# Attention over 4096 positions: the product with the values in two column halves, its sums in four column quarters, and the side work in one list of items

### What does this kernel compute?

```python
# attention (8 heads of 256, keys and values through a latent of rank 64)
q = (x @ Wq.T).reshape(b, t, N_HEADS, HEAD_DIM)
kv_latent = x @ Wkv_down.T
k = (kv_latent @ Wk_up.T).reshape(b, t, N_HEADS, HEAD_DIM)
v = (kv_latent @ Wv_up.T).reshape(b, t, N_HEADS, HEAD_DIM)
attn = jax.nn.softmax(jnp.einsum('bqhd,bkhd->bhqk', q, k) * scale, axis=-1)
out = jnp.einsum('bhqk,bkhd->bqhd', attn, v)
# spectral norm, for each of W_A, W_B, W_C: 10 times, then sigma
v = W.T @ u; v = v / (jnp.linalg.norm(v) + 1e-12)
u = W @ v;   u = u / (jnp.linalg.norm(u) + 1e-12)
# recurrence
h = h @ A.T + xb_t
```

### What was edited?

- The product of a tile is two matmuls with 64 weight columns, one for each head, into the two column halves of the array (output partitions 0-63 and 64-127). The sums are made for two tiles at a time: four matmuls with 32 columns of ones, into the four column quarters. Once per sweep a matmul with SEL adds the quarters and spreads them (item "n"); VectorE then takes the reciprocal of 128x512 in four pieces and makes one multiplication, where it had two reciprocals and two multiplications of 64x512.
- All side work is one list of items, each in one half of the buffer FB, evacuated in order: "v" (the product of Wo and Wv_up, 8 items, now within the attention), "s" (half a power-iteration step), "g", "n" and "u" (a unit). An item of matmuls issues 2 per tile, so a unit of 8 takes 4 tiles; a unit of transposes takes 2 tiles, 4 in each.
- The steps of W_A run first, one in 22 tiles, then those of W_B and W_C. 24 units are put between the steps of W_A, the others start at tile 254 on.
- The square root of the bound is an exp of half a log on ScalarE, not a power on GpSimd.

```diff
-                t.matmul(psB[:, 0:512], LAv[:, kt, 64:192], p[:, 0:512], start=(kt == 0), stop=(kt == NKT - 1))
-                t.matmul(psB[:, 512:1024], LAv[:, kt, 0:128], p[:, 512:1024], start=(kt == 0),
-                         stop=(kt == NKT - 1)).then_inc(S["at_pv"], 1)
+                for a in range(2):
+                    ins = t.matmul(psB[a * 64:(a + 1) * 64, 0:512], LAv[:, kt, :], p[:, a * 512:(a + 1) * 512],
+                                   start=(kt == 0), stop=(kt == NKT - 1))
+                if kt % 2:
+                    for j in range(4):
+                        o = ((n - 1) % 4 + j // 2) * 1024 + (j % 2) * 512
+                        ins = t.matmul(psB[j * 32:(j + 1) * 32, 512:1024], ONC[:], PT[:, o:o + 512],
+                                       start=(kt == 1), stop=(kt == NKT - 1))
+                ins.then_inc(S["at_pv"], 1)
...
-                if unit is not None:
-                    for _ in range(3 if uq < 6 else 2):
-                        pe_unit(t, unit, uq)
-                        uq += 1
-                    if uq == 8:
-                        unit = None
-                if n < N:
+                if n in IT_OF:
+                    x, q = IT_OF[n], 0
+                if x is not None:
+                    for _ in range(4 if IT[x][1] == "u" and IT[x][2] % 24 >= 16 else 2):
+                        if x is not None and pe_item(t, x, q):
+                            x = None
+                        q += 1
+                if n < NTL:
                     emit_PV(n)
...
-            g.wait_ge(S["bd_v"], 40 + 2)
-            g.tensor_tensor(negC[:], negC[:], halfv[:], ALU.pow).then_inc(S["bd_r"], 1)
...
+            s.wait_ge(S["bd_v"], 42)
+            s.activation(negC[:], negC[:], AF.Ln, bias=epsv[:]).then_inc(S["bd_r"], 1)
+            s.wait_ge(S["bd_r"], 1)
+            s.activation(negC[:], negC[:], AF.Exp, scale=0.5).then_inc(S["bd_r"], 1)
...
-                    s.wait_ge(S["at_pv"], n - 3)
+                    s.wait_ge(S["at_pv"], n - 3 + (n + 1) % 2)
...
+        def pe_item(t, x, q):
+
+            kind, a, h = IT[x][1:]
+            if q == 0 and x >= 2:
+                t.wait_ge(S["fb_v"], x - 1)
...
+            elif kind == "n":
+
+                t.wait_ge(S["at_oc"], a + 1)
+                ins = t.matmul(fb(x), SEL[:], OC[:, 512:1024], start=True, stop=True)
+                last = True
...
+        def dve_norm(v, s, j):
+
+            x = X_OF["n", s, 0]
+            if j == 0:
+                v.wait_ge(S["fb_v"], x + 1)
+            if j < 4:
+                v.reciprocal(ORC[:, j * 128:(j + 1) * 128], OC[:, 512 + j * 128:640 + j * 128]).then_inc(S["at_ov"], 1)
+            else:
+                v.wait_ge(S["at_ov"], NOV * s + 4)
+                v.tensor_tensor(OTp[:, s * 512:(s + 1) * 512], OC[:, 0:512], ORC[:, 0:512], ALU.mult).then_inc(S["at_ov"], 1)
```

More of the change, by code:

```diff
@@ L87, in build_nc @@
         isg2 = isig[:, 6:7]
+        isg4 = isig[:, 7:8]
         uf = [sbt(f"uf{w}", [128, 8]) for w in range(3)]
@@ L149, in build_nc @@
         N_CST_POOL = 4
+        NCN = 13
         SUF = BIG2.bitcast(F32)
@@ L249, in build_nc @@
         latT = WA[:, 0:4096]
-        LA = WA[:, 4096:10240]
-        LAv = LA.rearrange("p (k c) -> p k c", c=192)
+        LAv = WA[:, 4096:6144].rearrange("p (k c) -> p k c", c=64)
+        ONC = WA[:, 6144:6176]
+        SEL = WA.bitcast(F32)[:, 3200:3328]
         WQP = WA[:, 10240:15360]
@@ L318, in pool_front @@
             g.memset(ub[1], 0.03125).then_inc(S["sp_i"], 1)
-            g.wait_ge(S["vo_p"], 8)
+            g.dma_start(out=f8(WN[0]), in_=dram8(I["wa"])).then_inc(S["sn_ld0"], 16)
+            g.dma_start(out=f8(WN[1]), in_=dram8(I["waT"])).then_inc(S["t1_ld"], 16)
+            g.dma_start(out=f8(WN[2]), in_=dram8(I["wb"])).then_inc(S["sn_ld1"], 16)
+            g.wait_ge(S["fb_p"], 8)
             g.memset(ub[2], 0.03125).then_inc(S["sp_i"], 1)
-            for w in range(3):
-                g.dma_start(out=f8(WN[w]), in_=dram8(I[WNAMES[w]])).then_inc(S[f"sn_ld{w}"], 16)
         def dve_stats(v, j):
@@ L480, in pe_front @@
                     pe_proj(t, PROJ[j])
[L482 to L496, removed]
         def dve_front(v):
@@ L509, in dve_front @@
             v.tensor_scalar(negC[:], negC[:], lmx[:, 8:9], None, ALU.mult).then_inc(S["bd_v"], 1)
-            v.wait_ge(S["bd_r"], 1)
+            v.wait_ge(S["bd_r"], 2)
             v.tensor_scalar(negC[:], negC[:], -0.0625 * 1.01, -1.0, ALU.mult, ALU.add).then_inc(S["bd_v"], 1)
-            for g in range(8):
-                v.wait_ge(S["vo_p"], g + 1)
-                v.tensor_copy(WVO[:, g * 512:(g + 1) * 512], psB[:, (g % 2) * 512:(g % 2 + 1) * 512]).then_inc(S["vo_v"], 1)
         def act_front(s):
-            s.wait_ge(S["cn_g"], 9)
+            s.wait_ge(S["cn_g"], NCN)
             for j in range(18):
@@ L534, in build_nc @@
         NST = 32
+        NTL = NST * NKT
         NIT = 11
-        WNAMES = ("wa", "wb", "wc")
+        NOV = 5
         WN = [BIG1[:, w * 8192:(w + 1) * 8192] for w in range(3)]
+        WSP = [WN[0], WN[2], WN[2]]
         PT = BIG1[:, 24576:28672]
@@ L545, in build_nc @@
         FB_b = psB_b[:, 2048:4096]
-        SLOTS_SP = [(k, w) for k in range(NIT) for w in range(2)] + [(k, 2) for k in range(NIT)]
-        SLOT_N = [32 * k + 1 + 11 * w for k in range(NIT) for w in range(2)] + [352 + 22 * k for k in range(NIT)]
+        SLOTS_SP = [(k, w) for w in range(3) for k in range(NIT)]
         NSLOT = len(SLOTS_SP)
-        SLOT_OF = {n: i for i, n in enumerate(SLOT_N)}
-        SIG_N = 364
+        A_AT, A_STEP = 20, 22
+        SIG_AT = 254
+        BC_AT = [264 + 31 * k for k in range(NIT)] + [626 + 30 * k for k in range(NIT)]
         XP = [WN[0], WN[1], SCR.bitcast(BF16)[:, 0:8192], SCB[:, 0:8192]]
@@ L558, in build_nc @@
         NUNIT = 24 * NLEV - 8
[L560 to L566, removed]
-            return out
-        UNIT_N = unit_starts()
-        UNIT_OF = {n: u for u, n in enumerate(UNIT_N)}
-        POW_ST = {3: m16_d, 4: m32_d, 5: m64_d, 6: m128_d, 7: m256_d}
+        POW_ST = {3: m16_d, 4: m32_d, 5: m64_d, 6: m128_d, 7: m256_d}
@@ new lines, in item_tiles, with items, put @@
+        def item_tiles(kind, a):
+            if kind in "gn":
+                return 1
+            return 2 if kind == "v" or (kind == "u" and a % 24 >= 16) else 4
+        def items():
+            out = [(1 + 2 * g, "v", g, 0) for g in range(8)]
+            free, u, bc, g1 = 17, 0, 0, False
+            def put(n, kind, a, h=0):
+                out.append((n, kind, a, h))
+                return n + item_tiles(kind, a)
+            sums = 0
+            while u < NUNIT or bc < 2 * NIT or sums < NST:
+                n = free
+                k = (n - A_AT) // A_STEP
+                if sums < NST and n >= 32 * (sums + 1) + 2:
+                    free = put(n, "n", sums)
+                    sums += 1
+                elif n >= A_AT and k < NIT and ("s", k) not in [(i[1], i[2]) for i in out]:
+                    free = put(put(n, "s", k, 0), "s", k, 1)
+                elif n < SIG_AT:
+                    if u < 24 and n >= A_AT + A_STEP and (n + 4 - A_AT) // A_STEP == k:
+                        free = put(n, "u", u)
+                        u += 1
+                    else:
+                        free = n + 1
+                elif not g1:
+                    free = put(n, "g", 0)
+                    g1 = True
+                    free += 6
+                elif bc < 2 * NIT and n >= BC_AT[bc]:
+                    free = put(put(n, "s", NIT + bc, 0), "s", NIT + bc, 1)
+                    bc += 1
+                elif bc == NIT and ("g", 1) not in [(i[1], i[2]) for i in out] and n >= BC_AT[NIT - 1] + 16:
+                    free = put(n, "g", 1)
+                elif u < NUNIT:
+                    if u % 24 == 0 and free == out[-1][0] + item_tiles(*out[-1][1:3]) and out[-1][1] == "u":
+                        n += 2
+                    free = put(n, "u", u)
+                    u += 1
+                else:
+                    free = n + 1
+            return out
@@ new lines, in build_nc @@
+        IT = items()
+        NX = len(IT)
+        X_OF = {i[1:]: x for x, i in enumerate(IT)}
+        XU_LAST = X_OF["u", NUNIT - 1, 0]
+        IT_OF = {i[0]: x for x, i in enumerate(IT)}
+        E_OF = {i[0] + item_tiles(i[1], i[2]) + 1: x for x, i in enumerate(IT)}
+        V_AT = [IT[X_OF["s", i, 1]][0] + 5 for i in range(NSLOT)]
+        D_OF = {V_AT[i] + 1 + c: (i, c) for i in range(NSLOT) if SLOTS_SP[i][0] < NIT - 1 for c in range(8)}
+        U_OF = {V_AT[i] + (10 if SLOTS_SP[i][0] < NIT - 1 else 1): i for i in range(NSLOT)}
@@ L573, in lev_in @@
+        G_OF = {IT[X_OF["g", w, 0]][0] + 5: w for w in range(2)}
+        N_OF = {IT[X_OF["n", s, 0]][0] + 4 + 2 * j: (s, j) for s in range(NST) for j in range(5)}
+        assert IT[-1][0] <= NTL + 8 and XU_LAST < NX
         def lev_in(l):
@@ L577, in lev_out @@
```

(187 more changed lines are left out.)

107 lines of the change are left out of this document (30 added, 77 removed).

### What did one profiled run look like?

How to read it: one execution, slowest core, us unless ns; L and a number is a source line. 1 busy time by engine, 2 the same in 40 slices (tenths; PEclk the granted TensorE clock), 3 DMA queues, 4 the chain that set the end, 5 groups by cost and what they waited for, 6 DMA issues and landing times.

```text
span 2957.2 us, 44855 instructions; the slowest of 8 cores (2943.4 to 2957.2 us)
## 1 busy us (share of the span) xinstructions
PE 2314.3 (78%) x14272; PEld 1097.9 (37%) x14448; DVE 1536.4 (52%) x3075; ACT 1734.7 (59%) x2010; POOL 231.0 (8%) x263
## 2 busy tenths in 40 slices
PE   1555699999888898988898884687888778888884
PEld 1322122222222222322232221465665566555552
DVE  3343399998656553332333323655555412666665
ACT  2323399999866676767776763566666502444442
POOL 2121200000000000000000000111111000110100
PEclk9776799999999998999999996898999888888885
DMA  8511500000100010000000015333333260434432
GB/s 154 124 43 36 86 1 1 1 1 1 29 1 1 1 29 2 1 29 1 29 29 1 29 36 107 96 91 101 93 95 100 72 186 16 125 100 120 101 114 72
DMA packets 60489, 166.66 MB, mean 56 GB/s; under 512 B 11367, under 2 KB 12392, under 8 KB 60264
## 3 DMA queue, kind: packets, MB, share of 16 engines
q0 software_dynamic: 31216, 68.60, 13.0%
q1 hardware_dynamic: 29048, 95.18, 9.0%
HBM read 144.28 MB, written 44.04 MB: 64 GB/s over the span
## 4 chain that ended last, share of the span: by engine, by line
PE 54%; DVE 22%; issue 13%; ACT 7%; DMA 2%; DVEq 1%; POOL 0%; ACTq 0%; another core or an unknown queue 0%; SPq 0%; POOLq 0%
PE psA L652 8%; PE psB L622 8%; PE psB L664 6%; PE psB L663 6%; PE psB L601 5%; PE psB L1367 4%; PE psA L1675 3%; PE psA L412 3%; DVE SCR L735 2%; DVE SCR L734 2%; DVE BIG L1297 2%; PE psB L1650 2%; DVE SCR L1130 2%; DVE SCR L1301 1%; DMA SCR<-x 1%
## 5 line engine op out<-in xcount | busy, mean ns | idle before, releaser
L701 ACT ACTIVATE BIG<-psA,negC 128x1024 bf16<-128x1024 f32 x1024 | 1099.4, 1121 | 382.0 <-PE psA L652 381.3
L652 PE MATMUL psA<-BIG,WA 64*128 64x512 bf16 x2048 | 406.2, 392 | 17.8 <-ACT BIG L701 1.6
L663 PE MATMUL psB<-BIG,WA 128*128 128x512 bf16 x970 | 378.2, 390 | 28.0 <-DVE SCR L732 27.0
L664 PE MATMUL psB<-BIG,WA 128*128 128x512 bf16 x1006 | 389.5, 387 | 5.8 <-issue 3.1
L652 PEld LDWEIGHTS psA<-BIG,WA 64*128 64x128 bf16 x2048 | 103.9, 93 | 470.5 <-issue 470.5
L1039 ACT ACTIVATE SCB<-SCR 128x1024 bf16<-128x1024 f32 x96 | 101.2, 1054 | 148.8 <-DVE SCR L1130 102.0
L1658 ACT ACTIVATE WA<-psB,isig 128x512 bf16<-128x512 f32 x64 | 43.7, 683 | 230.3 <-PE psB L1650 230.3
L622 PE MATMUL psB<-BIG 128*128 128x512 bf16 x499 | 146.3, 395 | 33.7 <-DVE SCB L790 13.6
L622 PE MATMUL psB<-SCB,SCR 128*128 128x512 bf16 x495 | 145.6, 396 | 30.9 <-DVE BIG L790 25.2
L663 PEld LDWEIGHTS psB<-BIG,WA 128*128 128x128 bf16 x1024 | 101.6, 99 | 167.4 <-issue 100.8
L1367 PE MATMUL psB<-BIG 128*128 128x256 bf16 x1024 | 151.2, 312 | 14.4 <-ACT BIG L1433 14.3
(11 more groups left out here) (249 smaller groups left out, 3400.9 us busy)
## 6 DMA issues: line engine op xcount, KB each, us to landing
SCR<-x SPq DMA_DIRECT2D x64, 512.0 KB, 4.3
SCR<-bet POOLq DMA_DIRECT2D x64, 512.0 KB, 6.5
xres<-SCR SPq DMA_DIRECT2D x32, 512.0 KB, 2.6
SCR<-xres SPq DMA_DIRECT2D x32, 512.0 KB, 4.0
xout<-SCR SPq DMA_DIRECT2D x32, 512.0 KB, 2.8
m_d<-BIG SPq DMA_DIRECT2D x3, 2048.0 KB, 7.5
BIG<-m_d POOLq DMA_DIRECT2D x3, 2048.0 KB, 11.1
BIG<-wq POOLq DMA_DIRECT2D x4, 1024.0 KB, 35.0
```

The lines of the kernel that those rows point to most:

```text
L652: ins = t.matmul(psA[:, (n % 2) * 1024 + a * 512:(n % 2) * 1024 + (a + 1) * 512], latT[a * 64:(a + 1) * 64, kt * 128:(kt + 1) * 128], qTp[ ...
L663: t.matmul(psB[:, 0:512], LAv[:, kt, 64:192], p[:, 0:512], start=(kt == 0), stop=(kt == NKT - 1))
L664: t.matmul(psB[:, 512:1024], LAv[:, kt, 0:128], p[:, 512:1024], start=(kt == 0), stop=(kt == NKT - 1)).then_inc(S["at_pv"], 1)
L701: s.activation(PT[:, (n % 4) * 1024:(n % 4 + 1) * 1024], psA[:, (n % 2) * 1024:(n % 2 + 1) * 1024], AF.Exp, bias=negC[:, n // NKT:n // NKT ...
```

### How fast was the old version?

| | us |
|---|---|
| time, median of 3 (2953.6 to 2957.48) | 2954.86 |
| time of the profiled execution | 2958.77 |
| span of its slowest core | 2957.2 |
| TensorE matmul busy | 2314.3 (78%) |
| ScalarE busy | 1734.7 (59%) |
| VectorE busy | 1536.4 (52%) |

### What was expected?

TensorE was taken to set the pace where side work runs: 1003 us loaded tiles, 250 others and 40 waits make about 1293 against 1463, 170 less. With 8 and 5 us ahead, about 185 less: 2770 us, range 2650 to 2870.

### What happened to the run time?

Change in run time: -3.0%.

The changed kernel takes 2868.49 us (median of 3) against 2954.86: 0.9702 of the time, 95% interval 0.9674 to 0.973, or 86 us less. One of the three runs took 3009.36 us, 5% above the other two, and the ratio leaves it out.

A forecast was written before the change was run, and what follows sets the result against it.

The forecast's parts named there:

- I take 1.27: Attention tiles with side matmuls: 1.27 us each, between means of 1.19 and 1.34, for about 790 tiles, 1003 us.
- The change removes one matmul's time from each product: Attention's product with the values: column halves run together, saving one matmul's time, 0.22 us, a tile.
- The other tiles: Attention tiles without matmul items: 234 at ScalarE's exp time of 1.07 us, 250 us in all.
- The waits: Attention, at sweep and level ends: 40 us of waits for VectorE, added to the tiles' time.
- The start: Ahead of the attention: about 8 us of Wo-Wv product go, and 5 more with the root.
- the wait of 14.4 us for W_A: Within the attention: the 14.4 us for W_A's load are hidden, since its first step comes at tile 20.
- The way to a slower kernel: Attention's product and sums: mixed-size column pieces run in turn, about 1.75 us a loaded tile, kernel 3130 us; slower: 0.06.
- The rival that did act: Loaded attention tiles: changes to halves and quarters cost 0.1 us each as well, mean 1.34 us; no chance of its own.

### Why was the prediction wrong?

The prediction was 2770 us, 185 less than before, with a range from 2650 to 2870. Measured were 2868.49 us, 86 less: the right direction, less than half of the gain, and 1.5 us inside the range. **The main cause of the measured outcome is the schedule of items, which removed waits of TensorE for VectorE; the new product (one pair of matmuls in column halves a tile, its sums in quarters), put forward as a saving, costs time.** With the old product and the new schedule the kernel took 2825 us, 131 less than before; the new product on top of that made it 2868, 43 more. In the old schedule the new product alone, even without the matmul that adds the quarters, made the kernel 3011 us, 55 more than the 2956 beside it. So: -131 by the schedule, +43 by the product, -88; the direct comparison gave -86.

**The step that failed is the price of a loaded tile, "I take 1.27".** A loaded tile is one with two side matmuls; 792 of the 1024 tiles are. The prediction had two means for it: 1.19 us if only the change of the array to row halves and back costs 0.1, and 1.34 if the changes to column halves and quarters do too; it took the middle. It measured 1.197 without sums and 1.527 with them, 1.36 on average. Every change of the array's shape costs about 0.11 us, whether to row halves, column halves, quarters or the whole array. With sums and product in one shape the sums followed after 0.24 us instead of 0.34; with the product made for two tiles at once, the same matmuls and one change less took 2.60 us a pair of tiles instead of 2.72, and the kernel 2802 us. The Trainium skill states this rule in TensorEngine Tiling (Array Packing), Key Properties: "Changing tiling mode (not just tile) drains the TensorE". The traces agree that such a change costs time, and put 0.11 us on it. The prediction had itself read 0.1 us for the change to row halves from the trace before, which spoke for the 1.34. 792 tiles times 0.09 are 71 us of the 97 by which the attention came out longer than forecast (1390 against 1293).

**"The change removes one matmul's time from each product" was true and not enough.** The halves do run together (2048 matmuls busy 424 us). But the old product had the shape of the side work ahead of it, and so no change between them. Per pair of loaded tiles the new one saves two matmuls' time (0.43 us), adds one for the sums (0.22), one change to halves in each tile (0.22) and one to quarters (0.12): 0.13 us more, and 0.14 were measured (2.72 against 2.58). The prediction compared its new tile with the old one of three side matmuls, 1.51 us, and never with an old product and two, which the trace before has at 1.29:

```profile
1200.60 0.39 PE L652 MATMUL psA<-BIG,WA 64*128 64x512 bf16 x2
...
1200.93 0.60 PE L622 MATMUL psB<-BIG 128*128 128x512 bf16 x2
...
1201.89 0.39 PE L652 MATMUL psA<-BIG,WA 64*128 64x512 bf16 x2
```

**The other tiles were 27 us too short:** 234 at ScalarE's 1.07 us were counted, 250 us; the 232 others took 277 at their medians. The matmul that adds the quarters is in 32 bits and takes 1.06 us of TensorE once a sweep, with the change of shape behind it, which makes its tile 1.7 or 2.0 us long. The prediction left it out. The 1.07 itself was a busy time: in tiles with no side work at all the next scores start after 1.005 us.

**The waits: 40 us forecast, 34 measured,** but what they were before was not asked. What the tiles of the attention take over the median of their kind came to 185 us before. So 145 of the 170 us forecast for the attention were waits, though the prediction never names them as a gain, and only about 20 were its cheaper tiles. The waits did fall by 151, and the tiles took 82 us more. That the time still fell just inside the range is luck as far as the reasons go: a gain in waits that the prediction did not look for covered a cost that it took for a gain. With the old product and the new schedule the waits fell to 73 us, and the attention started 17 us earlier: together 129 of that kernel's 131 us. Its tiles at their medians, with two side matmuls in place of three, took 1271 us where they took 1274 before, so the thinner side work was worth little by itself. The new product then made them 1356, 85 more, and 39 of those came back in shorter waits. In each of the 20 sweeps from tile 388 on TensorE had idled 2.5 to 8.1 us behind VectorE's 8.2 us of division, and behind one such wait, of 7.93 us, the product matmuls took 0.63 instead of 0.38 us (granted clock 0.70 from 1116 to 1126 us). Cutting up that division into pieces alone took the old kernel to 2902 us, 54 less, although it brought new waits of its own (78 us for the sweep's copy instead of 27). What the schedule does beyond that, another 77 us of which up to 17 lie ahead of the attention, was not taken apart by a run; that most of it comes from the wider spacing of the power iterations is read from the traces only.

**The start** was worth 21 us (first scores at 304 instead of 325 us) where 13 were forecast; the wait of 14.4 us for W_A is gone as forecast, and the part behind the attention is unchanged. In sum, between the two profiled spans: 69 us in the attention and 21 ahead of it make the 90 between 2957.2 and 2866.9.

**The way to a slower kernel,** column pieces that run one after another, did not happen. Its 1.75 us a tile is the sum of the matmuls and of the change to row halves alone; with the changes to column halves and quarters that it speaks of it would have been 1.89, and even at 1.75 its other terms give about 3150 us and not 3130. The rival that did act, a cost of every change of shape, stood in the prediction as a case of 1.34 and was given half its weight.

### What carries over to other kernels?

Packing a matmul into column halves pays only if the matmuls that it saves outweigh the changes of the array's shape that it adds. Here a pair of tiles saved one matmul's time on balance (0.22 us) and got three changes more (0.33). So write the order of TensorE down with each matmul's shape, count the changes, and price each (0.11 us here, half a matmul of 512 columns). Where shapes must mix, collect work of one shape, as with the product of two tiles at once. And before crediting a change of several parts to the part with the clearest arithmetic, list the waits of the engine that sets the pace: here the waits behind an 8 us block on VectorE at a fixed place were worth 54 us by themselves, and the rearranged matmuls cost 43.

### What did the runs show of the hardware?

- A change of the array's shape cost 0.10 to 0.12 us at a granted clock of 1.00, between 64\*128, 128\*128, 128\*64 and 128\*32. The weights of the sums are loaded 0.34 us after the start of the product when the shape changes (1201.80 to 1202.14 us in the changed kernel) and 0.03 us after it when it doesn't (1202.89 to 1202.92 us in the changed kernel with its sums in halves as well).
- Two column halves and four column quarters, each with its own 512 columns of data, take the time of one matmul: 0.21 us a matmul in halves, 0.10 in quarters (busy time over count).
- A reciprocal's time went with its columns and not its partitions: 64x512 took 3.35 us, 64x128 0.95 (the changed kernel with the full-width product) and 128x128 0.93 (means). So 128 partitions at once halve the work.
- After a wait of 7.93 us TensorE's matmuls took 0.63 instead of 0.38 us (1116.67 us in the trace before). The attention's mean granted clock was 0.95 in the kernel before, with a wait of 2.5 us or more in each of 20 sweeps, and 0.99 after, without them.
